# Six expert buffers, expert tiles ahead of the inter-chunk stage, and half of the head norm inside it

### What is the reference?

```python
# branch 1, delta-rule attention (B=4, L=1024, D=128, H=16 heads of 8)
def step(S, inp):
    q_t, k_t, v_t, b_t = inp
    pred = einsum('bhk,bhkv->bhv', k_t, S)
    S = S + b_t[..., None, None] * (k_t[..., None] * (v_t - pred)[..., None, :])
    return (S, einsum('bhk,bhkv->bhv', q_t, S))
_, o = scan(step, S0, (qT, kT, vT, bT))
o = o * rsqrt(mean(o * o, axis=-1, keepdims=True) + EPS) * norm_w    # head norm
attn = o.reshape(B, L, D) @ Wo.T + bo
# branch 2, top-1 mixture of 8 experts over the 4096 tokens
idx = argmax(router_probs)
h = relu(xn @ W1[idx] + b1[idx])
y = (h @ W2[idx] + b2[idx]) * gate
x = x + attn + y
```

### Which lines change?

There are six weight buffers; three lie where they lay, three in tDE, whose first part holds queries and values that the token loop has used up after 13 tokens, so their first fetches wait for these tokens and run during the loop. The working tiles `wide` move to the second half of tDE. The number of tile calls ahead of the inter-chunk stage goes from 17 to 20; the other five are placed two ahead of each of the first steps. The mean, root, reciprocal and spread of the first four groups of the head norm, and their scaling, are placed inside the inter-chunk stage. The squares on ScalarE move behind the last tiles. The addition of `bo` to the input on GpSimd moves from behind the last tile's rows to ahead of the first.

```diff
--- before.py
+++ after.py
@@ -38,9 +38,10 @@
 EW = 2 * F0 + FS + 1
 EARLY_LOGITS = 12
 SLOTS_AT = 14
-WB = 3
+WB = 6
+EARLY_EXPERTS = 3
 IN_ROWS = N // ET
-STATES_AT = 16
+STATES_AT = 19
 CG, CH = 4, 8
 NG, NH = P // CG, P // CH
 GROUPS = [(0, 2), (2, 6)]
@@ -151,7 +152,7 @@
         W = columns(wt, EARLY)
         V = columns(wt, LATE)
         V.update(columns(tH[:, N - width(LAST):N], LAST))
-        G = columns(tBH[:, N + 64 + WB * EW:2 * N], ROUTE)
+        G = columns(tBH[:, N + 64 + EARLY_EXPERTS * EW:2 * N], ROUTE)
         M = columns(tC[:, tC_cols - width(SSM):tC_cols], SSM)
         ident = F["ident"]
 
@@ -186,7 +187,8 @@
         last_copy = copies[(T - 1) % 2]
         rows = tBH[:, 0:T * XW]
         rows3 = rows.rearrange("p (t n) -> p t n", n=XW)
-        experts = [tBH[:, N + 64 + n * EW:N + 64 + (n + 1) * EW] for n in range(WB)]
+        experts = [tBH[:, N + 64 + n * EW:N + 64 + (n + 1) * EW] for n in range(EARLY_EXPERTS)]
+        experts += [tDE[:, n * EW:(n + 1) * EW] for n in range(WB - EARLY_EXPERTS)]
         w1b, w2b = [e[:, 0:F0] for e in experts], [e[:, F0:2 * F0] for e in experts]
         b1b, b2b = [e[:, 2 * F0:2 * F0 + FS] for e in experts], [e[:, 2 * F0 + FS:EW] for e in experts]
         late_rows = tC[:, 0:2 * (NT - IN_ROWS) * XW]
@@ -222,7 +224,7 @@
 
 
         chainN, chainS, chainM = tJ[:, 0:1024], tJ[:, 1024:2048], tJ[:, 2048:4096]
-        wide = [tDE[:, n * 2048:(n + 1) * 2048] for n in range(2)]
+        wide = [tDE[:, N + n * 2048:N + (n + 1) * 2048] for n in range(2)]
         o_sq = tJ
         Sst = tK[:, 1024:2048]
 
@@ -236,7 +238,7 @@
             for n in PART_ORDER[2:4]:
                 part = slice(n * 2 * SC, (n + 1) * 2 * SC)
                 sp.dma_start(tA[:, part], x_d[:, part]).then_inc(x_in[n], 16)
-            sp.dma_start(tBH[:, N + 64 + WB * EW:N + 64 + WB * EW + width(ROUTE)], route_d).then_inc(s("route_in"), 16)
+            sp.dma_start(tBH[:, N + 64 + EARLY_EXPERTS * EW:N + 64 + EARLY_EXPERTS * EW + width(ROUTE)], route_d).then_inc(s("route_in"), 16)
             sp.dma_start(xs_d, blank_d).then_inc(s("blanked"), 16)
 
             sp.wait_ge(s("rows_ready"), 1)
@@ -251,7 +253,13 @@
                              experts_d[ds(e, 1)].rearrange("e p n -> p e n")).then_inc(s(f"expert{j % WB}_in"), 16)
 
             sp.wait_ge(s("experts_known"), 1)
-            for j in range(WB):
+            for j in range(EARLY_EXPERTS):
+                fetch_expert(j)
+            tokens_gone = -(-(WB - EARLY_EXPERTS) * EW // (2 * P))
+            for hf in (LO, HI):
+                sp.wait_ge(s(f"q_product{hf}"), tokens_gone)
+                sp.wait_ge(s(f"missing{hf}"), tokens_gone)
+            for j in range(EARLY_EXPERTS, WB):
                 fetch_expert(j)
             sp.wait_ge(s("qkv_done"), 3 * NS)
             sp.dma_start(wt[:, 0:width(LATE)], late_d).then_inc(late_in, 16)
@@ -276,7 +284,7 @@
                     n0 = 64 + half * 32
                     sp.dma_start(chainN[p0:p0 + H, :].rearrange("h (c n) -> h c n", c=C),
                                  maps_d[b][:, :, n0:n0 + 32].rearrange("c h n -> h c n")).then_inc(maps_in, 16)
-            for j in range(WB, STATES_AT):
+            for j in range(WB, STATES_AT + 1):
                 fetch_expert(j)
             sp.wait_ge(s("chained"), C - 1)
             for half in range(2):
@@ -288,7 +296,7 @@
             sp.wait_ge(states_out, 16 * 2 * B)
             sp.dma_start(tK[:, 0:1024].rearrange("p (h n) -> p h n", h=H),
                          states_d.rearrange("b c h a n -> (b c) h (a n)")).then_inc(states_in, 16)
-            for j in range(STATES_AT, NT):
+            for j in range(STATES_AT + 1, NT):
                 fetch_expert(j)
             for n in range(2):
                 sp.wait_ge(s(f"y0_sent{n}"), 32 * ((NT + 1 - n) // 2))
@@ -634,9 +642,13 @@
                 if n + 1 < NS:
                     widen(n + 1, (n + 1) % 2)
                 add_own(n, n % 2)
-            invert_roots(0)
+                if n == 5:
+                    invert_roots(0)
+                elif n >= 6:
+                    scale_o(2 * n - 12)
+                    scale_o(2 * n - 11)
             invert_roots(1)
-            for n in range(NS):
+            for n in range(4, NS):
                 scale_o(n)
 
             for i in range(NS):
@@ -990,15 +1002,15 @@
                     bias_out(j - 1)
                 if j >= 2:
                     gate_out(j - 2)
-                if j >= STATES_AT + 2:
-                    square_o(j - STATES_AT - 2)
+            square_o(0)
             bias_out(NT - 1)
             gate_out(NT - 2)
+            square_o(1)
             gate_out(NT - 1)
-            for n in range(NT - STATES_AT - 2, NS - 1):
+            for n in range(2, NS):
                 square_o(n)
-            roots(0)
-            square_o(NS - 1)
+                if n % 4 == 0:
+                    roots(0)
             roots(1)
 
             act.wait_ge(s("args_ready"), 1)
@@ -1377,19 +1389,20 @@
 
 
             for n in range(NS):
-                if STATES_AT + 1 + n <= NT + 1:
-                    ffn0_tile(STATES_AT + 1 + n)
+                for j in range(STATES_AT + 1 + 2 * n, min(STATES_AT + 3 + 2 * n, NT + 2)):
+                    ffn0_tile(j)
                 inter(n)
-                if n == NS - 1:
+                if n == 4:
                     pe.wait_ge(s("y0_gated"), 2 * NT)
-                    for k in range(3):
+                    for k in range(4):
                         mean(k)
-                if n >= NS:
+                elif n > 4:
+                    mean(n - 1)
+                if n >= 6:
                     spread(2 * n - 12)
                     spread(2 * n - 11)
-            for k in range(3, NS):
-                mean(k)
-            for n in range(NS):
+            mean(NS - 1)
+            for n in range(4, NS):
                 spread(n)
 
             pe.wait_ge(s("onT_ready"), NS)
@@ -1699,6 +1712,11 @@
                     scatter(2 * (t - SLOTS_AT))
                     scatter(2 * (t - SLOTS_AT) + 1)
 
+            pool.wait_ge(x_again, 16)
+            pool.wait_ge(late_in, 16)
+            x3 = tA[:].rearrange("p (t n) -> p t n", t=T)
+            link(g.tensor_tensor(x3, x3, V["bo"].unsqueeze(1).broadcast_to([P, T, P]), ALU.add))
+
             for j in range(NT):
                 for n in range(2):
                     pool.wait_ge(s("y0_gated"), 2 * j + n + 1)
@@ -1706,10 +1724,6 @@
                                          y_tile[j % 2][:, n * P:(n + 1) * P], None, bounds_check=N - 1,
                                          oob_is_err=False).then_inc(s(f"y0_sent{j % 2}"), 16)
 
-            pool.wait_ge(x_again, 16)
-            pool.wait_ge(late_in, 16)
-            x3 = tA[:].rearrange("p (t n) -> p t n", t=T)
-            link(g.tensor_tensor(x3, x3, V["bo"].unsqueeze(1).broadcast_to([P, T, P]), ALU.add))
             pool.wait_ge(s("y0_in"), 16)
             for i in range(NS):
                 xi = tA[:, i * SC:(i + 1) * SC]
```

### What does the profiler show before the change?

One profiled execution on the slowest core, in us unless ns is written; L12 is line 12 of the kernel. 1 busy time (PEld: TensorE's weight loads), 2 busy tenths in 40 slices (PEclk: granted clock), 3 DMA queues, 4 the chain that ended last, 5 costly groups with the idle time before them and its releaser, 6 DMA issues.

```text
span 893.7 us, 9952 instructions
## 1 busy us (share of the span) xinstructions
PE 777.0 (87%) x3488; PEld 515.0 (58%) x3488; DVE 515.8 (58%) x785; ACT 365.9 (41%) x641; POOL 386.0 (43%) x317
## 2 busy tenths in 40 slices
PE   3997997989989677588789975899997999998998
PEld 2553554445545344477679934689676465655565
DVE  7469989999998997087043458743507101004433
ACT  1533533444444333356535428500334555553331
POOL 1116596559987898024422292000007233246400
PEclk9989999999999899889979857898898999998999
DMA  7000020002001006934622041000000000000001
GB/s 302 1 0 1 0 82 13 0 1 90 12 16 61 12 19 190 84 125 137 174 93 75 1 179 25 1 1 1 1 1 0 1 1 1 1 0 1 23 23 48
DMA packets 31998, 40.19 MB, mean 45 GB/s; under 512 B 19208, under 2 KB 25224, under 8 KB 31376
## 3 DMA queue, kind: packets, MB, share of 16 engines
q1 hardware_dynamic: 29456, 35.35, 14.7%
q0 software_dynamic: 2496, 4.24, 1.4%
HBM read 31.64 MB, written 11.91 MB: 49 GB/s over the span
## 4 chain that ended last, share of the span: by engine, by line
PE 59%; DVE 27%; issue 9%; POOL 2%; ACT 2%; DMA 0%; DVEq 0%; ACTq 0%; POOLq 0%; PEldq 0%
DVE ps L537 6%; DVE tK L544 5%; PE state L1304 5%; PE state L1434 5%; DVE tK L530 5%; PE state L1314 4%; PE state L1226 4%; PE ps L1355 4%; PE ps L1157 3%; PE ps L1554 3%; PE state L1532 3%; PE state L1538 3%; PE state L1545 3%; PE state L1597 2%; PE ps L1588 2%
## 5 line engine op out<-in xcount | busy, mean ns | idle before, releaser
L1680 POOL TENSOR_TENSOR tI<-tJ,tDE 128x512 f32<-128x512 f32 x128 | 161.1, 1292 | 71.8 <-ACT tJ L901 71.3
L1226 PE MATMUL state<-tK,fx 128*128 128x512 f32 x256 | 133.5, 646 | 41.0 <-DVE tK L544 40.6
L901 ACT ACTIVATE tJ<-state 128x1024 f32<-128x1024 f32 x64 | 65.4, 1023 | 126.1 <-DVE tK L530 122.9
L1226 PEld LDWEIGHTS state<-tK,fx 128*128 128x128 f32 x256 | 48.0, 201 | 107.6 <-DVE tK L544 65.5
L1157 PE MATMUL ps<-tC,wt 128*128 128x512 f32 x192 | 94.9, 614 | 1.2 <-ACT tC L871 0.8
L530 DVE TENSOR_TENSOR tK<-state,tFG 128x1024 f32<-128x1024 f32 x62 | 75.2, 1214 | 15.2 <-PE state L1226 14.7
L537 DVE TENSOR_REDUCE ps<-tK 128x128 f32<-128x1024 f32 x64 | 78.3, 1224 | 1.1
L544 DVE TENSOR_TENSOR tK<-tFG,ps 128x1024 f32<-128x1024 f32 x64 | 77.8, 1215 | 1.1
L1304 PE MATMUL state<-tC,tBH 128*128 128x256 f32 x184 | 51.9, 431 | 24.0 <-issue 22.1
L1747 POOL TENSOR_TENSOR tK<-tJ 128x512 f32<-128x512 f32 x28 | 34.6, 1270 | 81.1 <-PE ps L1554 65.8
L1240 PEld LDWEIGHTS ps<-fx,tI 128*128 128x128 f32 x512 | 57.8, 141 | 18.9 <-issue 16.4
(11 more groups left out here) (259 smaller groups left out, 1399.2 us busy)
## 6 DMA issues: line engine op xcount, KB each, us to landing
tBH<-experts SPq DMA_DIRECT2D x23, 514.5 KB, 3.7
xs<-blank SPq DMA_DIRECT2D x1, 2990.0 KB, 16.4
tBH<-xs SPq DMA_DIRECT2D x1, 2080.0 KB, 9.4
tA<-x SPq DMA_DIRECT2D x4, 512.0 KB, 6.6
tA<-x SPq DMA_DIRECT2D x1, 2048.0 KB, 7.7
tBH<-y SPq DMA_DIRECT2D x1, 2048.0 KB, 8.8
out<-tA SPq DMA_DIRECT2D x8, 256.0 KB, 2.1
tBH<-last SPq DMA_DIRECT2D x1, 1344.0 KB, 12.3
```

The costliest lines, as they stand in the source:

```text
L901: a.activation(copies[t % 2][:, hf * HALF:(hf + 1) * HALF], state[:, hf * HALF:(hf + 1) * HALF], ACT.Copy).then_inc(s(f"state_copied{hf}"), 1)
L1226: last = t_.matmul(state[:, c:c + SC], lhsT=F["nident"], rhs=outer[:, c:c + SC], start=False, stop=True, skip_group_check=True)
L1680: last = g.tensor_tensor(out, half(copies[t % 2], hf)[:, :, n * HD:(n + 1) * HD, :], q.unsqueeze(2).broadcast_to([P, H // 2, HD, HD]), ALU ...
```

### How long did it take before?

| what | value |
|---|---|
| median of 3 runs | 889.69 us (888.32 to 891.78) |
| profiled execution, its own time | 895.56 us |
| span of its trace | 893.7 us |
| mean granted TensorE clock | 0.929 |
| PE busy | 777.0 us (87%) |
| DVE busy | 515.8 us (58%) |
| ACT busy | 365.9 us (41%) |
| POOL busy | 386.0 us (43%) |

### What did the forecast say?

The prediction took TensorE, starved by late weights, to set the pace: tiles ending near 443, then tile calls, steps and norm, put the output projection at about 521 instead of 541.45, a gain of 20 us, giving 870 us, range 858 to 878.

### What happened to the run time?

New time over old: 0.9858, so faster.

The kernel after takes 883.38 us (median of 6 executions, 875.60 to 890.46) and the kernel before 890.74 us (6 executions, 888.32 to 894.31). The ratio is 0.9858 with a 95% interval of 0.9818 to 0.9898, which is 12.6 us of 890.74 (9.1 to 16.2). The ratio leaves out one disturbed execution, that of 890.46 us. The two medians are only 7.4 us apart: of the other five executions of the kernel after, three lie between 883.35 and 883.45 us and two at 875.60 and 877.92 us. So the timed gain is known only roughly. The median lies above my range of 858 to 878 us, and the gain is less than the 20 us that I forecast. The profiled execution took 875.60 us, its span is 873.8 us; the profiled one of before took 895.56 us and is itself 5 us above its median, so the two spans differ by 19.9 us. I therefore compare stages, counted from the start of the first expert tile, rather than spans.

A forecast was written before the change was run, and what follows sets the result against it.

The forecast's parts named there:

- range of 858 to 878 us: Whole kernel: predicted time 870 us, range 858 to 878, with chance 0.95 of being faster by over 0.5%.
- The weights bound the tile stage: Expert tile stage: TensorE sets the pace but starves, tile 3 waiting 11.31 us for weights and tile 16 waiting 5.68 us.
- Tile calls of 4.14 us and an end of the tile stage 83 to 86 us after its start: Tile stage: with six buffers, seventeen calls (3 to 19) at 4.14 us end near 441-444.
- Bare inter-chunk steps run at half clock: Inter-chunk stage: five steps without tiles cost 17 us at full clock or 35 us at half; half was favoured.
- The first half of the norm hides between the steps or delays one by a few us, and the second half costs 13 us: Head norm: first half, one reciprocal of 3.35 us, hides or delays a step slightly; second half stays exposed, about 13 us.
- 526 us: Output projection: its start at a half clock, against about 508 with a full clock; the forecast settled on about 521.
- A gain of 20 us: Output projection: starts at about 521 instead of 541.45, and what follows keeps its length.
- The rival: Token-loop fetches and bare stretch disturb engines, clock stays half into projections, tiles still wait: 895 us; slower had chance 0.02.

### Why the prediction missed

- **The weights bound the tile stage: right, and this is the main cause of the gain.** TensorE stood still for 22.1 us ahead of up projections before and not at all after. The six buffers alone, in the old order, gave a ratio of 0.9862, as much as the whole change with 0.9858; everything of the change but the buffers gave 1.0195, a slower kernel, and a wait of 10.9 us for tile 3 was back.
- **Tile calls of 4.14 us and an end of the tile stage 83 to 86 us after its start: right in kind, too long.** A call took 3.90 us and the stage 78.4 us against 96.2 us. The 4.14 us came from a stretch that was itself held by waits: an up projection took 1.97 us behind a wait and 1.73 us otherwise. This alone would have made the gain larger than forecast.
- **Bare inter-chunk steps run at half clock: right, but not carried through.** The forecast had the projection at 508 us for a full clock and at 526 us for a half one; it leaned to the half one and then wrote 521 us, a blend. The half clock came: once it was down, bare steps took 6.8 to 7.0 us at a granted clock of 0.50, TensorE being busy throughout, where 7.1 us was forecast. The same steps with tile work ahead took 3.50 us at 1.00 when the last tiles were spread one to a step. The Trainium skill, "TensorE: Matmul & The Clock Gate", section "What's actually happening", says that the throttled state is the default and activity releases it. Here the clock stayed at 0.50 although TensorE was busy without a gap: six bare steps in a row took 39.49 us. The Trainium skill, "TensorE: Matmul & The Clock Gate", section "HAM oscillation — how this bites in real kernels", ties the fall of the clock to waits in which TensorE idles. Here it fell from 1.00 to 0.50 between 456.5 and 457.5 us, while the last pause, of 0.6 us, lay at 449.2, and the measurement decides.
- **The first half of the norm hides between the steps or delays one by a few us, and the second half costs 13 us: wrong, and this is the step that failed.** TensorE was the engine without slack, and what was put between the steps was paid in full: 1.87 us for four means, 1.84 and 1.85 us for two single ones and 2.01 us for two spreads before the last step, 7.6 us in all. From the last step to the projection it took 17.7 us instead of 13, as two more single means and two spreads (5.7 us) stand ahead of the norm's second half. With the norm wholly behind the steps the projection started 163.8 us after the first tile, 4.0 us sooner, which is 19.4 us less than the 183.2 us before, close to the 20 forecast. With only the last four means put together it started at 161.8 us, 5.9 us sooner, and the ratio was 0.9796. The Trainium skill, "TensorE: Matmul & The Clock Gate", section "Part 3: Packing small matmuls — row/col tiling", says that matmuls that use only a part of the array can run at the same time, each in its own tile of it. The trace agrees: four means whose outputs lie at partitions 0, 32, 64 and 96 took 1.87 us in a row, one alone 1.84.
- **That 526 us came true is in part luck.** Counted from the first tile it is 167.7 us, and 167.7 us is what the trace shows. But the terms that the forecast names add up to 518 us (443, then 27 for tile calls and three steps, 35 for five bare steps, 13 for the norm) and to 500 us with a full clock; the other 8 us stand in no term. Against the named terms the tile stage was 6.3 us shorter, the tile calls and the first three steps 2.4 us longer, the five bare steps 0.4 us shorter, and the norm 12.3 us longer.
- **A gain of 20 us: too large.** In the traces the stretch from the first tile to the projection fell by 15.5 us (183.2 to 167.7), of which the tile stage gave 17.8 us, and the stage behind it took 2.3 us back. What follows up to the end kept its length (352.2 and 352.8 us), as forecast. The timed gain was 12.6 us by the ratio (9.1 to 16.2) and 7.4 us by the medians. The rest of the difference of 19.9 us between the two spans lies in the token loop, which ended 5.0 us sooner in that one execution.
- **The range of 858 to 878 us was too narrow.** The traced execution, with 875.60 us, lay inside it, and it was the shortest of six: its first tile started at 353.3 us, against 356.6 to 358.5 us in the four other traces with early fetches, and its mean granted clock was 0.929. Three executions between 883.35 and 883.45 us, which set the median, had a mean clock of 0.917 to 0.920. None of them was traced, so where their 8 us went stays open.
- **The rival (slower, 895 us, because fetches disturb the token loop and the clock stays low) did not come true.** The first tile started at 353.3 to 358.5 us in the five traces with early fetches and at 358.3 and 360.0 us in the two without. The low clock did come, from 457 to 521 us, but it did not stay: from 525 to 530 us, in the projection, it was 0.97. The tiles did not wait for weights.

What stays open: the kernel with only the buffers shows as large a ratio as the whole change, and its projection starts 5.9 us sooner. From the first tile to the end of the trace it takes 517.0 us, the whole change 520.5 and the whole change with the norm behind the steps 514.2. Whether the reordering costs some us or nothing is below what the intervals of the times can tell. What it is in the tile work that keeps the clock up was not separated either.

### What carries over to other kernels?

When an engine waits for transfers, give it buffers first and time that alone: here they alone gave as much as the whole change, and the reorder that came with them was paid for with TensorE's time. Look at the granted clock before wide matmuls (here the tiles', 256 columns) are moved away from a long run of narrow ones (here 32 columns): in this kernel the run alone kept TensorE fully busy at half its clock. Before work is moved into another stage "to hide it", ask whether its engine idles there, and keep small matmuls that can share the array next to each other.

### What was not expected of the hardware?

- A stretch of 39.49 us in which TensorE was busy without a gap ran six equal steps at 6.58 us each on average, against 3.50 us for the step before it. Being busy in the profile did not keep the clock.
- The start of the first tile moved between 353.3 and 360.0 us in seven traces, one of each kernel, whose token loops run the same arithmetic. From 80 to 353 us the granted clock was 0.97 in the kernel after, 0.96 in the one before, and 0.95 in the slowest, the one with three buffers again. The five with early fetches alone lie 5.2 us apart, close to half of the gain studied here, though their loops are the same. Stages are therefore better counted from the first tile than compared by whole spans.
